# One transformer block on eight cores: reordered first loads, the bias rows split on ScalarE and VectorE, and small changes in the attention and expert stages

## The chip, the cores and the metric

The kernel runs on the 8 cores of one Trainium2 chip, two cores to each of the four batch rows. The metric is the time of one execution in microseconds, taken on the slowest core.

## What is computed

Attention with a block mask, a layer norm, a mixture of 64 experts with a shared MLP, and a second layer norm:

```python
qkv = x @ w_qkv.T + b_qkv                      # 16 heads of 16, blocks of 128 tokens
scores = einsum('bhqd,bhkd->bhqk', q * scale, k) + mask
x = layernorm(x + softmax(scores) @ v @ w_out.T + b_out)
probs = softmax(x @ router_w + router_b); tw, ti = top_k(probs, 8); tw /= tw.sum()
routed = sum over 64 experts of tw * (silu(x @ W1 + B1) @ W2 + B2)
shared = sum over 2 MLPs of silu(x @ SW1 + SB1) @ SW2 + SB2
out = layernorm(x + routed + shared)
```

In the mask a block sees itself and the one global block, and the global block sees all. Each core computes 512 of the 1024 tokens of its batch row (half of the global block and three or four blocks of its own) against all 1024 keys.

## The kernel before, in words

**Precision.** Every fp32 operand of a product is split into two fp16 parts: ScalarE writes the high part (a scaled copy), VectorE the low part (scaled value less the high part), and TensorE multiplies high by high, low by high and high by low. `input_high` and `input_low` do this for the inputs, `qk_high` and `qk_low` for queries and keys, `split_group` (GpSimd, expert weight groups 0 to 5) and `weight_high` and `weight_low` (the last four groups) for the expert weights.

**First loads.** SyncE issues, on one queue and in this order: attention weights of the first contraction half (`wa`, 256 KB), x of that half (`xk`, 512 KB), the bias rows (two copies of 10.5 KB, after VectorE has zeroed `braw`), weights and x of the second half, router weights, `b2` and `hidden_bias` (the three small inputs, one semaphore `s_small`), the value and output weights (512 KB), and expert weight groups 0 and 1 (`graw`, 1 MB each). ScalarE runs the eight `input_high` steps as loads land, then waits for all three small inputs (`s_small` at 48), writes their high parts (L468, L469), and only then `qk_high` of the six projections (L457). GpSimd splits the bias rows (L397 to L401). VectorE runs the eight `input_low` (L609), the two small lows (L620, L622) and six `qk_low` (L615).

**Stacks and maxima.** Queries and keys are spread over partitions by DMAs inside SBUF (`stack_keys`, `stack_queries`, L339), issued by SyncE, GpSimd and ScalarE. For four quads of heads there are twelve "maxima" each: TensorE multiplies queries by keys into one of three ring banks (L978, L981), VectorE reduces the bank to its maximum (L642). `max_rows` (L650 to L658) turns a quad's maxima into rows that are subtracted from the scores. Between the maxima TensorE also does 16 `half_values` (the value projection, placed by `VALUES_AFTER`).

**Scores.** The same loop runs 24 steps (six to a quad): `scores(n)` (L1021, L1033), an exponential on ScalarE (L492), and every second step `sum_values` (L1046). A finished quad is copied out of its one PSUM bank (`SUMS`) to `oacc` by ScalarE (L500), transposed by TensorE (`output_back`, L997) and normalized by VectorE (`normalize`, L670, L672). `BACK_STEP` places that at steps 10, 16 and 22 for quads 0 to 2, `FEATURE_STEP` places the transposes of the first two quads' result (`features`, L1006) at step 18. `attention_halves` (L679, L681) splits the latter. All of VectorE's work on the ring runs in the order of `ring_entries`; the sequence of TensorE in a step is ring entries, then scores, then `sum_values`.

**Last quad and first layer norm.** TensorE begins the output projection, transposes the last quad (L1114), VectorE normalizes it (L700), TensorE transposes again (L1120), ScalarE and VectorE write the high and low parts (L512, L705), the projection ends, and the layer norm follows: statistics (L717, L720), square root (L519), scale (L521, L729).

**Experts.** 40 chunks of 128 hidden units: 8 shared, 32 routed. `up`, SiLU on ScalarE, for routed chunks a multiplication by the gate row of its two experts on VectorE (`gated`, L756), `down`. For the first `PE_GATES` = 8 routed chunks TensorE makes the gate rows by a product with `pick` (L1187); for the others the gates go to HBM and come back spread over the partitions, four chunks to a pair of 512 KB DMAs into one of four `spread` tiles (L382).

Of the kernel before, what the change touches and what calls it, by code (L numbers as in the profile page):

```python
# [11 lines left out]
def post_ln_block_kernel(  # L12
# [43 lines left out]
    PE_GATES = 8  # L56
# [20 lines left out]
    VALUES_AFTER = [0, 0, 0, 0, 0, 0, 2, 4, 4, 6, 8, 8, 10, 12, 14, 16]  # L77
# [29 lines left out]
    BACK_STEP = {q: (q + 1) * STEPS + BACK_LAG for q in range(NQ - 1)}  # L107
# [43 lines left out]
    with ctx:  # L151
# [88 lines left out]
        s_blo = sem("bias_rows_loaded")  # L240
# [7 lines left out]
        s_bstep = sem("bias_split_steps")  # L248
# [17 lines left out]
        s_pv, s_oacc = sem("values_summed"), sem("quad_output_copied")  # L266
        s_rc = sem("reciprocal_sums_ready")
# [43 lines left out]
        VALUE_STEP, OUT_STEP = 6, 7  # L311

# [35 lines left out]
        def _(sp):  # L348
            for n, (is_weight, k, cols) in enumerate(INPUT_LOADS):
                dst, src = (wa, w_attn) if is_weight else (xk, x_keys)  # L350
                sp.dma_start(dst[:, k, cols], src[:, k, cols]).then_inc(s_in[n], 16)
                if n == 1:
                    sp.wait_ge(s_bzero, 1)
                    for j in range(2):
                        sp.dma_start(braw[64 * j:64 * j + 2, :], bias_rows).then_inc(s_blo, 16)
# [11 lines left out]
            stack_queries(sp, 3, s_stk[3])  # L367

# [22 lines left out]
        def _(pool):  # L391
# [3 lines left out]
            def split_bias(cols, n):  # L395

                pool.tensor_scalar(braw[:, cols], braw[:, cols], SW, 1.0, ALU.mult, ALU.mult).then_inc(s_bstep, 1)  # L397
                pool.wait_ge(s_bstep, 3 * n + 1)
                pool.tensor_scalar(bpair[:, cols], braw[:, cols], 1.0, 1.0, ALU.mult, ALU.mult).then_inc(s_bstep, 1)
                pool.wait_ge(s_bstep, 3 * n + 2)  # L400
# [928 lines left out]
```

## Time and profile before

| | us |
|---|---|
| median of 3 runs (195.81 to 215.53) | 197.15 |
| profiled execution, its own time | 195.31 |
| profiled execution, span of the slowest core | 193.5 |
| spans of the 8 cores | 191.2 to 193.5 |

The span runs from the first to the last instruction of a core; 1.8 us of the execution's time lie outside it. Granted TensorE clock: 0.992 to 1.000 of full speed on all cores. PE (TensorE) is busy for 174.4 us, DVE (VectorE) 128.2, ACT (ScalarE) 108.1, POOL (GpSimd) 75.1. Times in the rows are us from the span's start, unless marked ns.

### The profile page before, as it was taken

Reading aid. Unit: us, or ns where it says so; the run is one execution under the profiler, and the core shown is the slowest. Engines: PE = TensorE matmul, PEld = TensorE weight load, DVE = VectorE, ACT = ScalarE, POOL = GpSimd, SP = SyncE. Lnnn points to the kernel's source line nnn. Section 1 sums busy time; section 2 is a strip of 40 time slices with the busy share of each in tenths; the row PEclk is TensorE's granted clock in tenths of the full one; section 3 lists DMA queues with packets and bytes.
Section 4 is the critical chain, followed back from the end, with each engine's and each line's share of the span. In section 5 each row is a group of like instructions: output and inputs, shape, how many; then the busy total and the mean of one; then the engine's idle time right before and its main releaser. Section 6 shows DMA issues by size and latency. Waiting matters only on the chain.

```text
span 193.5 us, 4650 instructions; the slowest of 8 cores (191.2 to 193.5 us)
## 1 busy us (share of the span) xinstructions
PE 174.4 (90%) x1924; PEld 116.2 (60%) x1924; DVE 128.2 (66%) x251; ACT 108.1 (56%) x171; POOL 75.1 (39%) x100
## 2 busy tenths in 40 slices
PE   4889987885989898899999999999999999999990
PEld 1234764554556567676766666666656766666780
DVE  6399799894888316697354565897788444555473
ACT  3174441855476664599464656676686444444542
POOL 8195999998999999950000000000000000000000
PEclk9999999999999999999999999999999999999998
DMA  6896594055232231405016999917919000000003
GB/s 101 229 375 229 114 264 98 3 186 169 86 119 107 71 152 37 183 15 205 0 27 112 224 211 212 276 58 231 204 25 196 0 3 0 0 0 3 0 0 108
DMA packets 7916, 22.42 MB, mean 116 GB/s; under 512 B 1076, under 2 KB 1940, under 8 KB 6616
## 3 DMA queue, kind: packets, MB, share of 16 engines
q1 hardware_dynamic: 6552, 14.95, 31.1%
q0 software_dynamic: 1200, 6.98, 10.6%
q8 instruction: 15, 0.25, 0.5%
q10 hardware_dynamic: 144, 0.20, 0.5%
q14 instruction: 5, 0.04, 0.1%
HBM read 19.11 MB, written 0.66 MB: 102 GB/s over the span
## 4 chain that ended last, share of the span: by engine, by line
PE 73%; DVE 14%; DMA 4%; issue 4%; ACT 3%; DVEq 0%; SPq 0%; ACTq 0%
PE ps L875 56%; DVE mx L642 6%; PE ps L1046 4%; DMA xk<-x_keys 4%; PE ps L978 2%; DVE xl L609 2%; PE ps L884 2%; DVE gx L642 1%; PE ps L1021 1%; PE ps L1033 1%; DVE wal L609 1%; PE ps L1187 1%; DVE rows L658 1%; PE ps L981 1%; ACT L519 1%
## 5 line engine op out<-in xcount | busy, mean ns | idle before, releaser
L875 PE MATMUL ps<-gh,probs 128*128 128x256 f16 x320 | 54.4, 273 | 0.0
L875 PE MATMUL ps<-xh,gh 128*128 128x512 f16 (+1 forms) x172 | 47.8, 364 | 0.7 <-ACT xh L504 0.7
L535 ACT ACTIVATE wa<-ps,bcol 128x512 f32<-128x512 f32 x40 | 27.3, 686 | 34.1 <-PE ps L875 34.1
L875 PE MATMUL ps<-gl,probs 128*128 128x256 f16 x160 | 43.6, 273 | 0.0
L875 PEld LDWEIGHTS ps<-gh,probs 128*128 128x128 f16 x320 | 31.3, 98 | 11.3
L492 ACT ACTIVATE probs<-ps 128x1024 f32<-128x1024 f32 (+1 forms) x24 | 22.4, 954 | 11.3 <-PE ps L1033 11.1
L433 POOL TENSOR_TENSOR gl<-graw,gh 128x512 f16<-128x512 f32 x24 | 27.0, 1151 | 0.0
L875 PE MATMUL ps<-xh,gl 128*128 128x512 f16 (+1 forms) x86 | 24.3, 364 | 0.0
L642 DVE TENSOR_REDUCE mx<-ps 128x2 f32<-128x512 f32 x32 | 20.4, 686 | 4.9 <-PE ps L978 4.4
L875 PEld LDWEIGHTS ps<-xh,gh 128*128 128x128 f16 x172 | 16.6, 98 | 11.2 <-ACT xh L504 1.2
L761 DVE TENSOR_TENSOR probs<-xk,probs 128x512 f16<-128x512 f32 x32 | 21.9, 684 | 0.1
L546 ACT ACTIVATE probs<-xk 128x512 f16<-128x512 f32 x32 | 19.9, 623 | 3.2 <-DVE xk L756 3.2
L875 PEld LDWEIGHTS ps<-gl,probs 128*128 128x128 f16 x160 | 15.7, 98 | 1.8
L425 POOL TENSOR_SCALAR graw<-graw 128x512 f32<-128x512 f32 x24 | 14.2, 619 | 0.6 <-DMA graw<-w_ffn 0.4
L1046 PE MATMUL ps<-probs,vs 128*17 128x64 f32 (+2 forms) x352 | 12.2, 274 | 2.4 <-issue 1.7
L428 POOL TENSOR_SCALAR gh<-graw 128x512 f16<-128x512 f32 x24 | 14.2, 612 | 0.0
L875 PEld LDWEIGHTS ps<-xh,gl 128*128 128x128 f16 x86 | 8.4, 98 | 8.9
L756 DVE TENSOR_TENSOR xk<-wa,ps 128x512 f32<-128x512 f32 x8 | 5.5, 689 | 11.9 <-PE ps L1187 11.9
L770 DVE SCALAR_TENSOR_TENSOR gl<-graw,gh 128x512 f16<-128x512 f32 x16 | 10.9, 683 | 0.0
L756 DVE TENSOR_TENSOR xk<-wa,last_spread 128x512 f32<-128x512 f32 x8 | 5.5, 693 | 8.1 <-ACT wa L535 8.1
L756 DVE TENSOR_TENSOR xk<-wa,ks 128x512 f32<-128x512 f32 x8 | 5.5, 692 | 7.5 <-ACT wa L535 7.5
L558 ACT ACTIVATE gh<-graw 128x512 f16<-128x512 f32 x16 | 9.9, 616 | 0.0
(159 smaller groups left out, 265.7 us busy)
## 6 DMA issues: line engine op xcount, KB each, us to landing
graw<-w_ffn POOLq DMA_DIRECT2D x6, 1024.0 KB, 6.0
graw<-w_ffn SPq DMA_DIRECT2D x4, 1024.0 KB, 9.2
qs<-gate_rows SPq DMA_DIRECT2D x4, 512.0 KB, 7.2
last_spread<-gate_rows SPq DMA_DIRECT2D x4, 512.0 KB, 9.3
ks<-gate_rows SPq DMA_DIRECT2D x4, 512.0 KB, 16.9
xk<-x_keys SPq DMA_DIRECT2D x2, 512.0 KB, 7.7
wa<-w_attn SPq DMA_DIRECT2D x2, 256.0 KB, 5.1
wa<-w_attn SPq DMA_DIRECT2D x1, 512.0 KB, 7.2
```

The costliest lines, as they stand in the source:

```text
L425: pool.tensor_scalar(src[:, cols], src[:, cols], SW, 1.0, ALU.mult, ALU.mult).then_inc(s_split, 1)
L428: pool.tensor_scalar(high[:, cols], src[:, cols], 1.0, 1.0, ALU.mult, ALU.mult).then_inc(s_split, 1)
L433: pool.tensor_tensor(low[:, cols], src[:, cols], high[:, cols], ALU.subtract).then_inc(s_split, 1)
L492: act.activation(probs[unit % 2][:, 2 * c:2 * c + 2, 0:w], ps[:, score_bank(n, 0):score_bank(n, 0) + 2, 0:w], ACT.Exp, scale=HD**-0.5 / SQ ...
L535: act.activation(hs[c % 4], ps[:, c % U_BANKS, :], ACT.Silu, bias=bcol[:, c:c + 1], scale=1.0 / (SX * SW)).then_inc(s_silu, 1)
L546: act.activation(hh[c % 4], hc[c % 4], ACT.Copy).then_inc(s_hh, 1)
L642: dve.reduce_max(dst, src, axis=AX.X).then_inc(s_free, 1)
L756: dve.tensor_tensor(hc[c % 4], hs[c % 4], gates, ALU.mult).then_inc(s_hc, 1)
L761: dve.tensor_tensor(hl[c % 4], hc[c % 4], hh[c % 4], ALU.subtract).then_inc(s_hl, 1)
L770: dve.scalar_tensor_tensor(low, raw, SW, high, ALU.mult, ALU.subtract).then_inc(s_wlow, 1)
L875: last = pe.matmul(dst, s, m, start=start and n == 0, stop=stop and n == len(terms) - 1, skip_group_check=skip)
L1046: last = pe.matmul(ps[32 * g:32 * g + HD + 1, SUMS, dst:dst + w], vs[:, i, 4 * q + g, :], probs[unit % 2][:, g, src:src + w], start=u == 0 ...
```

## The change

- x of the first contraction half is issued by ScalarE on its own queue. SyncE's order becomes: first weights, first part of the bias rows (512 columns), second weights, second part (832 columns), second x, value and output weights, router weights, `b2`, expert group 0, then `hidden_bias`, then its stacks, and only then expert group 1.
- The bias rows are split like the inputs: high part on ScalarE (`bias_high`), low part on VectorE (`bias_low`). GpSimd no longer does it, and starts on the expert weights only when all input lows and the small lows are there.
- The small lows on VectorE come after the third `qk_low` and not before the first.
- `VALUES_AFTER` has three `half_values` ahead of the first maxima and not six.
- `BACK_STEP` of quad 1 goes from 16 to 19, `FEATURE_STEP` from 18 to 21. VectorE, and not ScalarE, copies quad 2 to `oacc`. ScalarE copies the last quad in two halves with a semaphore step each.
- VectorE writes the second `last_features_low` before the statistics of the first two tiles.
- `PE_GATES` is 4: TensorE makes four gate rows, and the DMAs spread seven groups of four.

```diff
-    PE_GATES = 8
+    PE_GATES = 4
-    VALUES_AFTER = [0, 0, 0, 0, 0, 0, 2, 4, 4, 6, 8, 8, 10, 12, 14, 16]
+    VALUES_AFTER = [0, 0, 0, 2, 2, 4, 4, 6, 6, 8, 8, 10, 10, 12, 14, 16]
-    BACK_STEP = {q: (q + 1) * STEPS + BACK_LAG for q in range(NQ - 1)}
+    BACK_STEP = {0: STEPS + BACK_LAG, 1: 3 * STEPS + 1, 2: 3 * STEPS + BACK_LAG}
...
         @block.sync
+            def load_bias(n):
+                cols = BIAS_SPLITS[n]
+                sp.wait_ge(s_bzero, n + 1)
+                for j in range(2):
+                    sp.dma_start(braw[64 * j:64 * j + 2, cols], bias_rows[:, cols]).then_inc(s_blo[n], 16)
...
-                if n == 3:
-                    sp.dma_start(rwraw, router_w).then_inc(s_small, 16)
-                    sp.dma_start(b2raw, b2).then_inc(s_small, 16)
-                    sp.dma_start(bcol[:, :], hidden_bias).then_inc(s_small, 16)
-            for g in range(2):
-                sp.dma_start(graw[g][:, :], w_ffn[g, :, :]).then_inc(s_early[g], 16)
+                if n in (0, 2):
+                    load_bias(n // 2)
+            sp.dma_start(rwraw, router_w).then_inc(s_small, 16)
+            sp.dma_start(b2raw, b2).then_inc(s_small, 16)
+            sp.dma_start(graw[0][:, :], w_ffn[0, :, :]).then_inc(s_early[0], 16)
+            sp.dma_start(bcol[:, :], hidden_bias).then_inc(s_small, 16)
...
             stack_queries(sp, 3, s_stk[3])
+            sp.dma_start(graw[1][:, :], w_ffn[1, :, :]).then_inc(s_early[1], 16)
...
         @block.gpsimd
-            split_bias(slice(0, B_OUT), 0)
-            split_bias(slice(B_OUT, BW), 1)
...
+            pool.wait_ge(s_low, OUT_STEP + 1)
+            pool.wait_ge(s_sml, 2)
             for g in range(POOL_GROUPS):
                 split_group(g)
...
         @block.scalar
+            def bias_high(n):
+                act.wait_ge(s_blo[n], 2 * 16)
+                cols = BIAS_SPLITS[n]
+                act.activation(bpair[:, cols], braw[:, cols], ACT.Copy, scale=SW).then_inc(s_bhigh, 1)
+            act.dma_start(xk[:, 0, :], x_keys[:, 0, :]).then_inc(s_in[1], 16)
             for step in range(OUT_STEP + 1):
+                if step == VALUE_STEP:
+                    bias_high(1)
                 input_high(step)
+                if step == 0:
+                    bias_high(0)
             act.wait_ge(s_small, 3 * 16)
...
+            act.wait_ge(s_pv, NQ * UNITS)
+            act.wait_ge(s_ring, ring_index("back", 1) + 1)
+            for h in range(2):
+                act.activation(oacc[1][:, HALF_TOKS[h]], ps[:, SUMS, HALF_TOKS[h]], ACT.Copy).then_inc(s_last_oacc, 1)
...
         @block.vector
+            input_low(0)
+            bias_low(0)
+            for step in range(1, VALUE_STEP):
                 input_low(step)
+            bias_low(1)
+            for step in range(VALUE_STEP, OUT_STEP + 1):
+                input_low(step)
+            for n in range(3):
+                qk_low(n)
             small_lows()
-            for n in range(6):
+            for n in range(3, 6):
                 qk_low(n)
...
                     normalize(q, r)
+                    if q == 1:
+                        dve.wait_ge(s_pv, (NQ - 1) * UNITS)
+                        dve.tensor_copy(oacc[0], ps[:, SUMS, :]).then_inc(s_oacc, 1)
...
             last_features_low(0)
+            last_features_low(1)
```

## Rows read from the trace of the kernel before

**Rows 1.** The chain that ended last, shares by engine.
```profile
PE 73%; DVE 14%; DMA 4%; issue 4%; ACT 3%; DVEq 0%; SPq 0%; ACTq 0%
```

**Rows 2.** Spans of two of the cores.
```profile
core 2: 193.5 us, clock 0.996
core 5: 193.1 us, clock 0.997
```

**Rows 3.** The chain in order of time, core 2, first stretch: start, length, what.
```profile
1.19 7.69 DMA xk<-x_keys
...
9.57 2.23 DVE xl L609 x2
```

**Rows 4.** Timeline of DVE, core 2: start, us, engine, line, operation, count [idle before].
```profile
5.72 0.63 DVE L609 SCALAR_TENSOR_TENSOR wal<-wa,wah 128x512 f16<-128x512 f32 x1
...
19.93 0.67 DVE L615 SCALAR_TENSOR_TENSOR xk<-ps,xk 128x512 f16<-128x512 f32 x1
...
23.53 2.48 DVE L642 TENSOR_REDUCE mx<-ps 128x2 f32<-128x512 f32 x4 [1.14 <-PE ps L978]
```

**Rows 5.** Timeline of POOL, core 2: the last step of the bias split.
```profile
15.53 1.59 POOL L401 TENSOR_TENSOR bpair<-braw,bpair 64x576 f16<-64x576 f32 x1
```

**Rows 6.** Timeline of SP, cores 2 and 5: issue of the first expert groups.
```profile
6.34 1.40 SPq L361 DMA_DIRECT2D graw<-w_ffn  x2
...
7.99 1.25 SPq L361 DMA_DIRECT2D graw<-w_ffn  x2
```

**Rows 7.** DMA issues: hidden bias and group 0 on core 2, group 0 on core 5.
```profile
bcol<-hidden_bias SPq DMA_DIRECT2D x1, 20.0 KB, 7.2
...
graw<-w_ffn SPq DMA_DIRECT2D x1, 1024.0 KB, 10.0
...
graw<-w_ffn SPq DMA_DIRECT2D x1, 1024.0 KB, 10.6
```

**Rows 8.** Timeline of ACT, core 5: from the small highs to the third projection.
```profile
16.47 0.29 ACT L468 ACTIVATE rwh<-probs 128x128 f16<-128x128 f32 x1
...
17.93 0.59 ACT L457 ACTIVATE xk<-ps 128x512 f16<-128x512 f32 x1
```

**Rows 9.** Timeline of DVE, core 5: third low part, first maxima.
```profile
19.27 0.67 DVE L615 SCALAR_TENSOR_TENSOR xk<-ps,xk 128x512 f16<-128x512 f32 x1
...
23.59 2.48 DVE L642 TENSOR_REDUCE mx<-ps 128x2 f32<-128x512 f32 x4 [1.85 <-PE ps L978]
```

**Rows 10.** Timeline of PE, cores 2 and 5: the wait inside one sum of values.
```profile
46.45 0.29 PE L1046 MATMUL ps<-probs,vs 128*17 128x64 f32 x4 [1.73 <-issue]
...
46.08 0.29 PE L1046 MATMUL ps<-probs,vs 128*17 128x64 f32 x4 [1.31 <-issue]
```

**Rows 11.** Core 2: POOL's issue of group 2; DMA packets from 44.1 to 45.2.
```profile
38.35 0.62 POOL L393 DMA_DIRECT2D graw<-w_ffn  x1
...
q8 instruction: 1, 0.02, 5.3%
q0 software_dynamic: 3, 0.00, 0.2%
```

**Rows 12.** Timeline of PE, core 2: last quad's first sum, third quad's transposes.
```profile
67.19 1.05 PE L1046 MATMUL ps<-probs,vs 128*17 128x512 f32 x8 [0.38 <-ACT braw L500]
68.17 0.66 PE L997 MATMUL ps<-ident,braw 128*128 128x128 f32 x4
```

**Rows 13.** Timeline of DVE, core 2: high and low of the first features.
```profile
64.06 0.69 DVE L679 TENSOR_SCALAR kh<-ps 128x512 f16<-128x512 f32 x1 [0.81 <-PE ps L1006]
64.79 0.69 DVE L681 SCALAR_TENSOR_TENSOR kh<-ps,kh 128x512 f16<-128x512 f32 x1
```

**Rows 14.** Core 2, first layer norm: table load and square root on ACT, DVE's low.
```profile
75.44 1.28 ACT L519 ACT_TABLE_LOAD   x1
76.73 0.29 ACT L519 ACTIVATE std<-mv,eps 128x2 f32<-128x2 f32 x1
...
76.54 0.39 DVE L705 SCALAR_TENSOR_TENSOR kh<-ps,kh 128x256 f16<-128x256 f32 x1
```

**Rows 15.** Core 2, chain in time: one gate row product; DMA issues from 100.65 on.
```profile
102.62 0.22 PE ps L1187
...
qs<-gate_rows SPq DMA_DIRECT2D x2, 512.0 KB, 7.6
```

**Rows 16.** Timeline of DVE, core 2: the fifth routed chunk's gating.
```profile
115.10 0.69 DVE L756 TENSOR_TENSOR xk<-wa,ps 128x512 f32<-128x512 f32 x1 [0.93 <-PE ps L1187]
```

More of the change, by code:

```diff
@@ L239, in post_ln_block_kernel @@
         s_bzero = sem("bias_rows_zeroed")
-        s_blo = sem("bias_rows_loaded")
+        s_blo = [sem(f"bias_rows_loaded{n}") for n in range(2)]
         s_in = [sem(f"inputs_loaded{n}") for n in range(5)]
@@ L348, in _ @@
         def _(sp):
-            for n, (is_weight, k, cols) in enumerate(INPUT_LOADS):
[L350 to L355, printed above, removed]
-                if n == 3:
-                    sp.dma_start(rwraw, router_w).then_inc(s_small, 16)
-                    sp.dma_start(b2raw, b2).then_inc(s_small, 16)
-                    sp.dma_start(bcol[:, :], hidden_bias).then_inc(s_small, 16)
-            for g in range(2):
-                sp.dma_start(graw[g][:, :], w_ffn[g, :, :]).then_inc(s_early[g], 16)
+            def load_bias(n):
[3 more added lines that the diff above has]
+                    sp.dma_start(braw[64 * j:64 * j + 2, cols], bias_rows[:, cols]).then_inc(s_blo[n], 16)
+            for n, (is_weight, k, cols) in enumerate(INPUT_LOADS):
+                if n != 1:
+                    dst, src = (wa, w_attn) if is_weight else (xk, x_keys)
+                    sp.dma_start(dst[:, k, cols], src[:, k, cols]).then_inc(s_in[n], 16)
+                if n in (0, 2):
[4 more added lines that the diff above has]
+            sp.dma_start(bcol[:, :], hidden_bias).then_inc(s_small, 16)
             sp.wait_ge(s_pool, 1)
@@ L494, in _ @@
                                scale=HD**-0.5 / SQ**2).then_inc(s_exp, 1)
[L495 to L496 removed]
+                done = q - 1 if s == 1 else -1
+                if 0 <= done < 2:
                     act.wait_ge(s_pv, (done + 1) * UNITS)
[L498 to L499 removed]
                     act.activation(oacc[done % 2], ps[:, SUMS, :], ACT.Copy).then_inc(s_oacc, 1)
+            act.wait_ge(s_pv, NQ * UNITS)
+            act.wait_ge(s_ring, ring_index("back", 1) + 1)
+            for h in range(2):
+                act.activation(oacc[1][:, HALF_TOKS[h]], ps[:, SUMS, HALF_TOKS[h]], ACT.Copy).then_inc(s_last_oacc, 1)
             def y_high(h):
@@ L623, in small_lows, with bias_low @@
                     .then_inc(s_sml, 1)
-            for step in range(OUT_STEP + 1):
-                input_low(step)
+            def bias_low(n):
+                cols = BIAS_SPLITS[n]
+                dve.wait_ge(s_bhigh, n + 1)
+                dve.scalar_tensor_tensor(bpair[HALF:128, cols], braw[HALF:128, cols], SW, bpair[HALF:128, cols],
+                                         ALU.mult, ALU.subtract).then_inc(s_blow, 1)
+            input_low(0)
+            bias_low(0)
+            for step in range(1, VALUE_STEP):
+                input_low(step)
+            bias_low(1)
[3 more added lines that the diff above has]
+                qk_low(n)
             small_lows()
-            for n in range(6):
+            for n in range(3, 6):
                 qk_low(n)
@@ L736, in build_pick @@
             def build_pick(n):
-                cols = slice(16 * n, 16 * n + 16)
+                width = 2 * PE_GATES
+                cols = slice(width * n, width * n + width)
                 dve.wait_ge(s_sel, 1)
-                dve.tensor_copy(pick[:, 1024 * n:1024 * n + 1024].rearrange("p (e m) -> p e m", m=HALF),
-                                sel[:, cols].unsqueeze(2).to_broadcast([128, 16, HALF])).then_inc(s_pick, 1)
+                dve.tensor_copy(pick[:, HALF * width * n:HALF * width * (n + 1)].rearrange("p (e m) -> p e m", m=HALF),
+                                sel[:, cols].unsqueeze(2).to_broadcast([128, width, HALF])).then_inc(s_pick, 1)
             dve.tensor_tensor(sel[:, :], ident[:, 0:2 * PE_GATES], ident[:, HALF:HALF + 2 * PE_GATES], ALU.add)\
```

29 lines of the change are left out of this document (9 added, 20 removed).

## The prediction

> **What bounds the kernel now.** I read the page's chain by engine first: 73% of the span is TensorE, 14% VectorE, 4% DMA [rows 1]. So the experts' stage is TensorE's own speed, and what a reordering can win lies ahead of it. Then the spans by core: the result is the slowest core, so two kinds count, core 2 and core 5 [rows 2].
>
> Next, the chain in order of time. Core 2 waits for x until 1.19 + 7.69 = 8.88, then VectorE's low parts are the chain: two take 2.23, 1.1 each [rows 3], while the same operation took 0.63 before GpSimd's bias split ran [rows 4]; that split lasts until 15.53 + 1.59 = 17.1 [rows 5]. The third projection's low part is done at 19.93 + 0.67 = 20.60, and the first maxima start at 23.53 [rows 4], 2.93 later (GpSimd's stack DMA and a product). On core 5 the third low part is done at 19.94 and the maxima start at 23.59 [rows 9], 3.65 later. From there to the layer norm VectorE's maxima and TensorE's short products alternate, with one wait that nothing in the profile explains: TensorE stands for 1.73 on core 2 and 1.31 on core 5 in the middle of a sum of values, charged to "issue" [rows 10].
>
> **The change, part by part.**
>
> *First loads.* What decides here is not x and not the bias. ScalarE waits for all three small inputs ahead of its first projection part, and `hidden_bias` is now issued behind the 1 MB of group 0. Do small transfers overtake? The 20 KB of `hidden_bias` took 7.2 from issue to landing [rows 7], so they waited for what was issued ahead. I therefore let it land where group 0 landed before: core 2, 6.34 + 10.0 = 16.3; core 5, 7.99 + 10.6 = 18.6 [rows 6, 7]; the bytes ahead are the same, only their order differs. x is issued at 0.74, ScalarE's first slot, where it stood at 1.19, so the stream gains 0.45 on core 2 (15.9). On core 5 I take 0.6 (18.0), as group 1 is no longer in flight beside it; bounds 18.6 (no gain) and 17.4 (twice the gain).
>
> The Trainium skill, "DMA: Bandwidth & Descriptors", section "Issuing engines are not separate DMA queues", says that DMAs of all issuers run on the same 16 engines and that several issuers save only the issue time. By that rule x's second queue is worth the 0.45 and no more; if it were worth more, rival B would be likelier than I make it.
>
> From the landing to the third high part takes (17.93 + 0.59) - 16.47 = 2.05 [rows 8], then 0.05 + 0.67 for the low part [rows 9]: 2.8. Core 2: 15.9 + 2.8 = 18.7 against 20.60, and 2.93 behind it as before: the maxima start 1.9 earlier. Core 5: 18.0 + 2.8 = 20.8 against 19.94, 0.85 later. Its 3.65 to the first maxima shrinks towards core 2's 2.93, since the stacks no longer queue behind group 1: -0.7. Sum for core 5: +0.15, bounds -1.0 and +1.3. The bias steps (a high and a low part of 512 columns at 0.6 each, one of 832 columns at about 1.0) lie in waits for x and for the small inputs. The three `half_values` moved behind the maxima stand under VectorE's reductions (four in 2.48 [rows 4]); they cost nothing while a pair of reductions takes longer than two of them. Small lows behind the third low part: 0.
>
> *The wait inside the sum.* Just as it ends on core 2, the DMA engines move one packet of the instruction queue (44.1 to 45.2), and the expert load that GpSimd issued at 38.35 is down to its last 3 packets [rows 11]. I read it as code for TensorE held up behind that 1 MB. After the change GpSimd's second group waits for group 1, issued behind SyncE's last stack; I put it 1 to 2 later against TensorE's place on core 5 and 2 to 3 later on core 2, so that the code is asked for before the load moves. I take all of the 1.73 on core 2 and half of the 1.31, 0.65, on core 5. Bounds for core 5: -1.31, and +0.4 if the wait grows to core 2's.
>
> *Third and fourth quad.* The first two quads' features ended at 64.06 [rows 13]; without them the next scores start some 0.7 earlier. But until quad 2's transposes at 68.17 [rows 12] TensorE now also does quad 1's transposes (0.66, as quad 2's), in place of its wait of 0.38 for ScalarE's copy, and the features come just ahead: VectorE's two halves, 0.69 + 0.69 [rows 13], must empty their bank first. That works out 0.1 later. The last quad's copy in halves hides behind a projection already begun: 0. In the layer norm the square root starts at 76.73, directly behind its table load (75.44 + 1.28 [rows 14]). The second low part (0.39) stood behind the statistics and now stands ahead: it waits for ScalarE, so the statistics end 0.2 later, and with them the root. Term: +0.3; bounds -0.7 (only the earlier scores count) and +0.6.
>
> *Gate rows.* Four products fewer at 0.22 on TensorE's chain [rows 15]: -0.87. The gates that replace them are issued from 100.65 and land 7.6 later (median of the pair, about 109 [rows 15]); the fifth routed chunk used its gate at 115.10 [rows 16], so 5 or more are in hand. Bounds -0.87 and 0. `pick` and its cast are shorter beside a busy TensorE: 0. Group 1 and with it GpSimd's split end 1 to 2 later, far ahead of use: 0.
>
> *Sum.* Core 2: 193.5 - 1.9 - 1.73 + 0.3 - 0.87 = 189.3. Core 5: 193.1 + 0.15 - 0.65 + 0.3 - 0.87 = 192.0, now the slowest. So the span falls by 1.5, and the profiled execution's 195.31 to 193.8. The timed runs lay higher than that execution: the lowest by 0.5, the median by 1.84. I add the 0.5: 194.3.
>
> **Rivals.**
>
> *A, slower: the small inputs come later than group 0 did.* One mechanism, ScalarE's wait for `hidden_bias`. For it: the order in SyncE's queue, and core 5's late group 0. Against: the same bytes ahead, and a sibling core with less in flight. Price: if the landing is 18.6 or later on core 5 and nothing of the 3.65 is won, the maxima start 1.5 later with 18.6 + 2.8 = 21.4 against 19.94; if then the wait inside the sum stays, core 5 goes to 193.1 + 1.5 + 0.3 - 0.87 = 194.0, and with that wait at core 2's size to 194.4: 0.9 over the span before, 196.2 on the profiled base, 196.7 as timed. It decides from a landing of 18.8 on (18.1 if nothing of the 3.65 is won), with the wait inside the sum as before.
>
> *B, a larger gain: the small inputs are no stop.* If `hidden_bias` lands with the value weights, ScalarE's L468 follows these directly, as it did at 16.47 on core 5 [rows 8], less 0.45 for x and about as much because the small inputs no longer stand ahead: 15.6, and 15.6 + 2.8 = 18.4 against 19.94, 1.5 earlier. With the 0.7 of the stacks and all of the 1.31 core 5 goes to 193.1 - 1.5 - 0.7 - 1.31 + 0.3 - 0.87 = 189.0. A core that had no wait inside the sum wins 1.3 less, so I put the slowest at 189.9: span -3.6, time 191.7, as timed 192.2. For it: in rows 7 a landing is that of the last engine to finish. Against: the 7.2 for 20 KB.
>
> *C, it does not do what it says:* the wait inside the sum stays as long and the first maxima gain only on cores that are not the slowest. Core 5: 193.1 + 0.15 + 0.3 - 0.87 = 192.7; -0.8, 194.5 on the base, 195.0 as timed.
>
> **How the numbers follow.** Forecast 0.45, A 0.1, B 0.25, C 0.2. A measurement of this kernel tells about 2% (3.9) from no change. The forecast is -0.8%, A +0.5%, C -0.4%, all within 2%; B is -1.8%, and with bounds on its better side it passes 2%. So faster 0.2 (most of B, a little of the forecast), slower 0.05 (A with bounds added), the same 0.75. The range: down to 191.5, beyond B's 192.2 by 0.7; up to 197.2, A's 196.7 and 0.5 more, which also holds the forecast on the median's base (193.8 + 1.84 = 195.6).
>
> **What would show it.** Right: on the slowest core, ScalarE idles ahead of L468 until `hidden_bias` lands, about as late as group 0; the low parts of L609 at 0.63; the wait inside the sum gone on cores like 2; square root 0.2 behind its table load; L1187 four times. Wrong: no idle time ahead of L468 (B), a first-maxima start later than 24.5 on the slowest core (A), or waits of over 0.5 on VectorE for spread gates, which no term allows for.

## The result and the profile after

The change makes no gain but a loss of about 1%. Against the kernel before, its time is 1.0099 [1.0063, 1.0134] times as long: 198.17 us median where 194.3 was forecast, the profiled execution at 196.84. The medians of these runs (198.24 before) show less of the difference than the ratio, which leaves disturbed runs out on both sides.

Line numbers below are those of the kernel after. The spans by core answer to [rows 2]:

```profile
core 0: 192.4 us, clock 0.997
core 1: 195.0 us, clock 0.988
core 2: 194.0 us, clock 0.994
core 3: 194.8 us, clock 0.991
core 4: 191.6 us, clock 0.985
core 5: 192.9 us, clock 0.986
core 6: 194.8 us, clock 0.978
core 7: 192.0 us, clock 0.987
```

Cores 2 and 5, on which the forecast was worked out, end at 194.0 and 192.9 (forecast 189.3 and 192.0); the slowest are now 1, 3 and 6. Core 1's chain answers to [rows 1]; its longest pieces ahead of the maxima stand under it (start, length, what):

```profile
PE 72%; DVE 11%; DMA 5%; issue 3%; ACT 3%; SPq 3%; POOL 1%; DVEq 0%; ACTq 0%
PE ps L899 57%; DVE mx L663 5%; PE ps L1071 4%; DMA bcol<-hidden_bias 4%; PE ps L1003 3%; PE ps L1046 2%; DVE gx L663 1%; PE ps L1058 1%; SPq L363 1%; PE ps L1006 1%; DMA qs<-xk 1%; DVE rows L679 1%; ACT kh L452 1%; PE ps L1022 1%; POOL qs L341 1%
...
8.42 8.59 DMA bcol<-hidden_bias
...
19.75 1.20 POOL qs L341 x2
20.95 1.88 DMA qs<-xk
```

A load of 20 KB is now 4% of the chain: 8.59 us from its issue to its landing at 17.01. To see where the rest went I cut each core's span at five instructions: VectorE's first maxima, the end of its last maxima, TensorE's transposes of the normalized features (L1162), VectorE's first step of the final layer norm, the end. Means of eight cores, in brackets the least and the most:

| stretch | before | after |
|---|---|---|
| start to first maxima | 23.23 [22.10, 23.75] | 23.19 [21.80, 24.50] |
| first to last maxima | 36.68 [35.65, 37.59] | 37.45 [35.71, 39.37] |
| last maxima to transposes | 17.01 [17.00, 17.01] | 17.54 [17.26, 19.45] |
| transposes to last chunk | 107.90 on all | 107.77 [107.03, 110.36] |
| last layer norm | 7.62 [7.43, 7.93] | 7.50 [7.41, 7.94] |

The first maxima do not come earlier. ScalarE stands ahead of L473 on every core, for 1.6 to 3.5, until `hidden_bias` lands 0.1 to 0.2 behind group 0. Core 1 and core 6 (timeline of ScalarE, idle time and what ended it in brackets):

```profile
17.03 0.31 ACT L473 ACTIVATE rwh<-probs 128x128 f16<-128x128 f32 x1 [1.59 <-DMA bcol<-hidden_bias]
...
17.69 0.31 ACT L473 ACTIVATE rwh<-probs 128x128 f16<-128x128 f32 x1 [3.52 <-DMA bcol<-hidden_bias]
```

TensorE then waits 2.2 to 3.9 for the first stacks with nothing else to do, since only three `half_values` stand ahead of the maxima, and on six cores its granted clock falls to 0.5 (1.2 GHz) for 3.4 us, on core 6 for 6.8, between 22 and 29.4 us. In the trace before it is 1.0 (2.4 GHz) there on every core. Windows of core 2, which kept its clock, and of core 1, which did not (busy us and number of instructions by engine, then the granted clock, the DMA engines' share, GB/s):

```profile
core 1: us, PE busy (x) PEld busy (x) DVE busy (x) ACT busy (x) POOL busy (x), PEclk, DMA share, GB/s
18.00:22.00 4.00, 2.18 (x32) 1.69 (x30) 3.83 (x8) 2.57 (x6) 2.25 (x5) 1.00 0.30 72
22.00:28.00 6.00, 4.82 (x54) 3.55 (x54) 3.60 (x7) 0.60 (x1) 5.97 (x12) 0.72 0.86 236
...
core 2: us, PE busy (x) PEld busy (x) DVE busy (x) ACT busy (x) POOL busy (x), PEclk, DMA share, GB/s
18.00:22.00 4.00, 2.17 (x32) 1.68 (x30) 3.81 (x8) 2.00 (x5) 2.81 (x6) 1.00 0.36 87
22.00:28.00 6.00, 5.42 (x79) 3.94 (x80) 4.74 (x9) 0.60 (x1) 5.97 (x12) 1.00 0.90 252
```

In the same 6 us core 1 gets through 54 products and 7 VectorE instructions, core 2 through 79 and 9. The timeline of TensorE on core 1 shows the pace: one set of score products and two `half_values` to the next set.

```profile
23.18 0.61 PE L1003 MATMUL ps<-ks,qs 64*128 64x256 f16 x4 [3.01 <-DMA qs<-xk]
23.73 0.39 PE L899 MATMUL ps<-wah,xh 128*128 128x128 f16 x2
...
25.34 0.61 PE L1003 MATMUL ps<-ks,qs 64*128 64x256 f16 x4
```

At half clock that is 25.34 - 23.18 = 2.16 us, while VectorE's pair of reductions takes 1.24 (four in 2.48 [rows 4]); so TensorE is the slower one until the clock is back near 26.3. Cores 0 and 2, at full clock, need 35.93 and 35.71 from the first to the last maxima; the others 37.08 to 39.37, or 37.1 to 38.1 without the waits charged to "issue" (those shown below, and 0.48 on core 6). That is 1.2 to 2.3 for the clock.

The second loss is in the experts' stage. Six cores need 107.03 to 107.10 there, as forecast; core 0 needs 109.54 and core 2 110.36. Core 2, timelines of VectorE, GpSimd and TensorE, and last core 0's VectorE:

```profile
83.18 4.38 DVE L787 SCALAR_TENSOR_TENSOR probs<-wa,probs 128x512 f16<-128x512 f32 x1 [1.09 <-ACT probs L555]
...
82.53 4.48 POOL L425 TENSOR_TENSOR gl<-graw,gh 128x512 f16<-128x512 f32 x4
...
87.62 0.39 PE L899 MATMUL ps<-gh,probs 128*128 128x256 f16 x2 [3.15 <-DVE probs L787]
...
80.33 5.23 DVE L764 CAST probs<-kl 128x512 f16<-128x512 f32 x1
```

VectorE's first low part of a hidden chunk, 0.69 elsewhere, takes 4.38: it ends half a microsecond after the last of four subtractions that GpSimd runs back to back from 82.53, and TensorE waits 3.15 for it. On core 0 the neighbour step, the cast of `pick` (L764), takes 5.23 in the same way. On the other six cores VectorE is held as well, in the step ahead of that cast (L767, 1.91 to 2.65 long, where it takes 0.16 on cores 0 and 6 of E10), but the low part behind it is then not late for TensorE. GpSimd's last subtractions come that late since it stood waiting for group 1 (waits of GpSimd, core 2):

```profile
POOL graw L417 <- DMA graw<-w_ffn: 3.7, 1, 3.7
```

Group 1 landed at 18.25 to 21.25 before and lands at 32.73 to 36.95 now. Of the waits of [rows 10], charged to "issue", core 2's 1.73 is gone; these are left or new (core 5; core 1, three; core 3):

```profile
46.49 0.29 PE L1071 MATMUL ps<-probs,vs 128*17 128x64 f32 x4 [0.76 <-issue]
...
46.70 0.29 PE L1071 MATMUL ps<-probs,vs 128*17 128x64 f32 x4 [0.48 <-issue]
54.01 0.85 PE L1071 MATMUL ps<-probs,vs 128*17 128x64 f32 x30 [0.50 <-issue]
60.20 0.27 PE L1003 MATMUL ps<-ks,qs 64*128 64x256 f16 x1 [0.88 <-issue]
...
75.85 0.44 PE L1144 MATMUL ps<-ident,kl 128*128 128x128 f32 x2 [1.97 <-issue]
```

### The profile page after: what moved, and what is told of

Same layout as the page of the kernel before. It is cut to its first block, busy times and chain, and to the rows that moved or that the text cites. A ratio compares the mean times of both kernels' runs of the same rounds, so it can differ in the third digit from the quotient of the medians.

```text
span 195.0 us, 4645 instructions; the slowest of 8 cores (191.6 to 195.0 us)
## 1 busy us (share of the span) xinstructions
PE 175.0 (90%) x1920; PEld 116.4 (60%) x1920; DVE 127.9 (66%) x255; ACT 108.3 (56%) x173; POOL 67.4 (35%) x94
## 4 chain that ended last, share of the span: by engine, by line
PE 72%; DVE 11%; DMA 5%; issue 3%; ACT 3%; SPq 3%; POOL 1%; DVEq 0%; ACTq 0%
PE ps L899 57%; DVE mx L663 5%; PE ps L1071 4%; DMA bcol<-hidden_bias 4%; PE ps L1003 3%; PE ps L1046 2%; DVE gx L663 1%; PE ps L1058 1%; SPq L363 1%; PE ps L1006 1%; DMA qs<-xk 1%; DVE rows L679 1%; ACT kh L452 1%; PE ps L1022 1%; POOL qs L341 1%
## 5 line engine op out<-in xcount | busy, mean ns | idle before, releaser
L780 DVE TENSOR_TENSOR xk<-wa,ks 128x512 f32<-128x512 f32 x12 | 8.3, 692 | 8.5 <-ACT wa L542 8.5
L1003 PE MATMUL ps<-ks,qs 64*128 64x256 f16 x64 | 7.0, 288 | 6.6 <-DMA qs<-xk 3.0
L780 DVE TENSOR_TENSOR xk<-wa,qs 128x512 f32<-128x512 f32 x8 | 5.5, 692 | 8.1 <-ACT wa L542 8.1
```

Of the source, the lines that this page charges most:

```text
L780: dve.tensor_tensor(hc[c % 4], hs[c % 4], gates, ALU.mult).then_inc(s_hc, 1)
L1003: last = pe.matmul(ps[:, banks[e], 256 * j:256 * j + 256], qs[head, q, c, TB * t:TB * t + TB], keys, start=True, stop=True)
```

## The experiments

My theory after reading the two traces: three costs follow from the order of SyncE's queue and from the three moved `half_values`. ScalarE waits for `hidden_bias`; TensorE, idle behind that, falls to half clock; and group 1, now last, makes GpSimd's split end beside VectorE's first hidden chunks. The rivals were that one of the three is all, or that code waits or another part of the change hold the time. A table of all runs stands at the end of this section.

**E1: `hidden_bias` ahead of group 0.**

```diff
-sp.dma_start(graw[0][:, :], w_ffn[0, :, :]).then_inc(s_early[0], 16)
 sp.dma_start(bcol[:, :], hidden_bias).then_inc(s_small, 16)
+sp.dma_start(graw[0][:, :], w_ffn[0, :, :]).then_inc(s_early[0], 16)
```

> The changed kernel with hidden_bias issued ahead of expert group 0, nothing else. Theory W+K (ScalarE's wait for hidden_bias makes the first maxima late, and the idle TensorE then loses its clock): the first small high part moves up by 2 or more us, the first maxima start 1.5 to 2.5 us earlier than in the changed kernel on each core, no half-clock stretch after 20 us on most cores, first to last maxima 35.7 to 36.5 us; time 0.98 to 0.99 of the kernel before. Theory T (the moved steps of the third and fourth quad, or the later code loads, are what costs): first maxima earlier, but first to last maxima stays at 37 to 39 us, time within 0.5% of the changed kernel (about 1.01).

Measured: 1.0024 [0.9982, 1.0065]. The first maxima come 1.7 earlier (mean 21.51), without half clock there, and the last maxima end 2.4 earlier in the mean than before the change (57.47 against 59.90). All of it is lost again: every core now waits 0.95 to 3.26 for L787, and on three cores the half clock comes at 85 to 92 instead. Core 0, VectorE and GpSimd:

```profile
81.67 4.49 DVE L787 SCALAR_TENSOR_TENSOR probs<-wa,probs 128x512 f16<-128x512 f32 x1 [1.57 <-ACT probs L555]
...
81.11 4.49 POOL L425 TENSOR_TENSOR gl<-graw,gh 128x512 f16<-128x512 f32 x4
```

Whoever brings the first stage forward meets GpSimd. One cost alone is not the answer.

**E2: the six `half_values` of before ahead of the maxima, and no other edit.**

```diff
-VALUES_AFTER = [0, 0, 0, 2, 2, 4, 4, 6, 6, 8, 8, 10, 10, 12, 14, 16]
+VALUES_AFTER = [0, 0, 0, 0, 0, 0, 2, 4, 4, 6, 8, 8, 10, 12, 14, 16]
```

> The changed kernel with the placement of the value products of the kernel before (six ahead of the first maxima), the wait for hidden_bias left in. Theory K (the clock falls because TensorE has too little to do ahead of the first maxima): three products more fill 1.2 us of the idle 2.2 to 3.9 us; the half-clock stretch is gone on the cores with short waits (2.2 to 3.0 us) and first to last maxima falls to about 36 there; time 0.995 to 1.005 of the kernel before. Theory T: the stretch from first to last maxima stays at 37 to 39 us, time about 1.01.

Measured: 1.0108 [1.0028, 1.0188], as the kernel after and above the 0.995 to 1.005 expected. Near the first maxima half clock is left on two cores of eight and the maxima take 35.98 in the mean, 1.5 less; the experts' stage takes 109.85, 2.1 more. Given back in the same place as in E1.

**E3: the kernel before, with `hidden_bias` issued between groups 0 and 1.**

```diff
-        sp.dma_start(bcol[:, :], hidden_bias).then_inc(s_small, 16)
 for g in range(2):
     sp.dma_start(graw[g][:, :], w_ffn[g, :, :]).then_inc(s_early[g], 16)
+    if g == 0:
+        sp.dma_start(bcol[:, :], hidden_bias).then_inc(s_small, 16)
```

> The kernel before with hidden_bias issued behind expert group 0 as its only change. Theory W: the first small high part follows the landing of group 0 (15 to 18.6 us), the first maxima start 0.5 to 2 us later than before on cores with late loads; time 1.003 to 1.01. If the wait costs nothing by itself: no core's first maxima later by over 0.3 us, time 1.00.

Measured: 1.0079 [1.0036, 1.0122]. That one line, without the rest of the change, costs nearly what the whole change does: L469 (the same step) starts when `hidden_bias` lands, at 15.3 to 18.7, the first maxima start 1.4 later in the mean, and five cores show half clock although six `half_values` stand ahead. In the experts' stage TensorE waits for nothing of GpSimd's, since group 1 stays early; the 108.60 to 109.05 of cores 4 to 7 there go with the third clock value of the last section. Core 3:

```profile
18.50 0.31 ACT L469 ACTIVATE rwh<-probs 128x128 f16<-128x128 f32 x1 [3.22 <-DMA bcol<-hidden_bias]
```

**E4: the kernel after, with ten products of ones that nothing reads, ahead of the maxima.**

```diff
 values_after(0)
+for _ in range(10):
+    pe.matmul(ps[:, 7, :], ones[:, 0:128], ones[:, :], start=True, stop=True)
```

> The changed kernel with ten more 128x512 products of ones into a bank that is written anew later, between the value products and the first maxima; they compute nothing that is used. Theory K: they cost nothing (TensorE waits there for 2.2 us or more), the half-clock stretch is gone on most cores, first to last maxima falls from 37 to 39 us to about 36, time 0.99 to 1.00 of the kernel before. Theory T: first maxima as late as in the changed kernel or up to 0.3 us later and 37 to 39 us to the last, time about 1.01.

Measured: 1.0025 [0.9988, 1.0063]. No core shows half clock, and the maxima take 35.67 to 36.09 on all eight, though they start as late as in the kernel after (23.17). So the idle TensorE is what costs the time there. The gain is taken further on: TensorE waits 1.36 to 2.53 for L787 on three cores, and 0.55 to 1.81, charged to "issue", ahead of its last transposes on five. Core 1, where the kernel after had 0.72:

```profile
22.00:28.00 6.00, 6.00 (x90) 4.47 (x89) 5.41 (x10) 1.98 (x7) 5.97 (x12) 1.00 0.92 260
```

**E5: `hidden_bias` ahead of group 0, and group 1 right behind it, ahead of SyncE's stacks.**

```diff
 sp.dma_start(bcol[:, :], hidden_bias).then_inc(s_small, 16)
+sp.dma_start(graw[0][:, :], w_ffn[0, :, :]).then_inc(s_early[0], 16)
+sp.dma_start(graw[1][:, :], w_ffn[1, :, :]).then_inc(s_early[1], 16)
```

> The changed kernel with hidden_bias ahead of group 0 and group 1 issued right behind it, ahead of SyncE's stacks. Theory P (GpSimd waits 2.6 to 4 us for group 1, so that its last run of four subtractions, which ended at 82.4 to 84.3 us before and ends at 82.7 to 85.9 with hidden_bias moved, meets VectorE's first low part of a hidden chunk, which now comes about 3 us sooner): GpSimd's last run ends at about 80.5 to 82, VectorE's first hidden low part takes 0.7 and not 4.5 us, layer norm to the last chunk takes 107.0 to 107.7 us and not 108 to 113; time 0.98 to 0.987 of the kernel before. Rival D (the stacks queue behind group 1 and the gain of the first maxima goes): first maxima later than 22.5 on the slowest core, time 0.99 to 1.00.

Measured: 0.986 [0.9797, 0.9924], the first kernel whose interval lies below 1. It rests on few executions, and its own stages are not shown; those of E7, which differs from it by one step, stand in the table.

**E6: group 1 early, `hidden_bias` left behind group 0.**

```diff
 sp.dma_start(bcol[:, :], hidden_bias).then_inc(s_small, 16)
+sp.dma_start(graw[1][:, :], w_ffn[1, :, :]).then_inc(s_early[1], 16)
 sp.wait_ge(s_pool, 1)
...
 stack_queries(sp, 3, s_stk[3])
-sp.dma_start(graw[1][:, :], w_ffn[1, :, :]).then_inc(s_early[1], 16)
```

> The changed kernel with group 1 issued ahead of SyncE's stacks, hidden_bias left behind group 0. Theory P with K: layer norm to the last chunk falls to 107.0 to 107.5 us on every core, but the late first maxima and the half-clock stretch (first to last maxima 37 us or more on several cores) stay; time 0.995 to 1.005 of the kernel before. If group 1's place does not matter: cores with 109 to 110 us in the experts' stage as in the changed kernel, time about 1.01.

Measured: 1.0025 [0.999, 1.006]. No wait of TensorE over 0.75 is left in the experts' stage; half clock stays on six cores and the first maxima are late. (The experts' stage stands at 108.09 to 109.66 for another reason, see the last section.)

**E7: E5 with the second low part back behind the statistics.**

```diff
 last_features_low(0)
-last_features_low(1)
...
+if h == 0:
+    last_features_low(1)
```

> As the kernel with hidden_bias and group 1 both early, and the second low part of the last features put back behind the statistics of the first two tiles. If that step costs as the layer norm's rows say: last maxima to the transposes of y falls from 17.27 to 17.0 to 17.15 us; time 0.1% below its neighbour, within the noise. If the step hides something: 17.27 or more.

Measured: 0.993 [0.9885, 0.9976]; its interval overlaps E5's, so the time tells nothing. The profile does: the square root starts 0.02 behind its table load (75.13 against 73.83 + 1.28) where the kernel after has 0.08, and the stretch to the transposes is 17.20 on seven cores instead of 17.26, where 17.0 to 17.15 was expected. Of the 0.25 by which the change lengthens this stretch, the low part is 0.06.

**E8: the kernel before with four gate rows on TensorE, and `pick` narrower to match.**

```diff
-PE_GATES = 8
+PE_GATES = 4
...
-cols = slice(16 * n, 16 * n + 16)
+width = 2 * PE_GATES
+cols = slice(width * n, width * n + width)
```

> The kernel before with four gate rows by TensorE and seven groups spread by DMA as its only change. By the sum in the prediction: layer norm to the last chunk 107.90 - 0.87 = 107.03 us on every core, nothing else moves, time 0.9955 of the kernel before (0.993 to 0.998). If the gates come too late or the DMAs disturb: over 107.3 us.

Measured: 0.9928 [0.9881, 0.9976]: 1.4 us, the interval from 0.5 to 2.3 holds the 0.87 that was forecast. In the profile the stage itself does not show it: it takes 108.22 to 109.66 and not 107.03, on a chip with the third clock value of the last section. The 107.03 stands in E9, E10 and E12.

**E9: E1, and group 1 issued behind SyncE's first query stacks, ahead of the last quad's.**

```diff
 stack_queries(sp, 1, s_stk[1])
+sp.dma_start(graw[1][:, :], w_ffn[1, :, :]).then_inc(s_early[1], 16)
 stack_keys(sp, 3, s_stk[3])
 stack_queries(sp, 3, s_stk[3])
-sp.dma_start(graw[1][:, :], w_ffn[1, :, :]).then_inc(s_early[1], 16)
```

> The kernel after, with hidden_bias ahead of group 0 and group 1 issued on SP behind its first query stacks, ahead of the last quad's. Theory (two costs: TensorE's clock behind the late first maxima, and GpSimd's last split beside VectorE's first hidden halves): hidden_bias early gives first maxima at 20.5 to 22.5 us without a stretch at half clock; group 1 lands at 20 to 27 instead of 32 to 35, GpSimd does not wait for it, and TensorE has no wait over 0.8 us in the experts' stage: ratio 0.98 to 0.99. Rival (the experts' wait comes from the earlier first maxima alone, whatever GpSimd does): 1 to 3 us of waits in the experts' stage remain and the ratio is 0.997 to 1.005.

Measured: 1.0112 [1.0052, 1.0172], which neither expected. The experts' stage is clean (107.03 on all cores), but the last quad's query stacks now queue behind the 1 MB, and TensorE waits for them in the middle of the maxima and comes out of the wait at half clock on all eight cores. Waits of TensorE, core 4, and SyncE's queue there:

```profile
PE ps L1003 <- DMA qs<-xk: 5.8, 1, 5.8
...
19.46 1.83 SPq L341 DMA_DIRECT2D qs<-xk  x3
21.33 0.80 SPq L371 DMA_DIRECT2D graw<-w_ffn  x1
22.18 3.66 SPq L341 DMA_DIRECT2D ks<-kh  x2
...
26.53 2.27 SPq L341 DMA_DIRECT2D qs<-xk  x3
```

Since the experts' stage also begins later here, this run does not tell whether GpSimd's place or the stage's own start matters; E10 and E11 do.

**E10: E5 with the six `half_values` of before.**

```diff
-VALUES_AFTER = [0, 0, 0, 2, 2, 4, 4, 6, 6, 8, 8, 10, 10, 12, 14, 16]
+VALUES_AFTER = [0, 0, 0, 0, 0, 0, 2, 4, 4, 6, 8, 8, 10, 12, 14, 16]
```

> The kernel after with hidden_bias ahead of group 0, group 1 early, and the six half_values of the kernel before ahead of the first maxima. If the place of half_values costs something only where TensorE stands idle before the first maxima, little is left to gain here, since hidden_bias no longer holds ScalarE: ratio 0.982 to 0.99, as with group 1 and hidden_bias early alone (0.986). If three half_values ahead are better in themselves, 0.99 to 1.0; if the half clock still cost 1 us there, 0.975 to 0.982.

Measured: 0.9881 [0.9833, 0.9929], 194.01 us median. Against E5 the place of `half_values` makes no difference that can be measured once `hidden_bias` is early; half clock for 3.4 us is still left on three cores, near 24 us. Four gate rows alone give 0.7% (E8) of the 1.2% here; as the two intervals overlap, what the reordered loads add to them is not told. All eight cores need 107.03 or 107.04 in the experts' stage; on core 6 GpSimd's last subtractions end at 76.97 + 4.50 = 81.47, just ahead of the cast of `pick`, which takes 0.43 where core 0 of the kernel after needed 5.23:

```profile
76.97 4.50 POOL L425 TENSOR_TENSOR gl<-graw,gh 128x512 f16<-128x512 f32 x4
...
81.87 0.43 DVE L764 CAST probs<-kl 128x512 f16<-128x512 f32 x1
```

**E11: E5 with GpSimd's split delayed by two memsets that nothing reads.**

```diff
+for n in range(2):
+    pool.memset(last_spread[:, :], 0.0).then_inc(s_pool, 1)
+    pool.wait_ge(s_pool, 4 + n)
 for g in range(POOL_GROUPS):
     split_group(g)
```

> The kernel after with hidden_bias ahead of group 0 and group 1 early (0.986 in an earlier run), and two memsets of 128x2048 on GpSimd ahead of its split, some 3.5 us, which nothing reads. Theory (GpSimd's last four subtractions beside VectorE's first hidden low parts are the second cost): the last run of subtractions ends 3 to 4 us later, at 84.5 to 88, VectorE's first low part takes 3 to 5 us, TensorE waits 1 to 4 us for it on most cores, and the ratio goes back up to 0.995 to 1.01. Rival (the gain came from the loads, not from when GpSimd ends): no such wait, ratio 0.983 to 0.99.

Measured: 1.0061 [1.0013, 1.0109], against 0.986 without the memsets, and 0.9881 for E10 on the same chip. Six cores wait 2.2 to 2.9 for VectorE's low part (L790 here); five of these six then show half clock near 86 us, and their experts' stage takes 109.6 to 111.7. The two cores whose maxima ended late (61.40 and 63.98) have no such wait and 107.03. Core 0, VectorE, GpSimd and the wait of TensorE:

```profile
82.57 3.89 DVE L790 SCALAR_TENSOR_TENSOR probs<-wa,probs 128x512 f16<-128x512 f32 x1 [1.58 <-ACT probs L558]
...
81.42 4.49 POOL L425 TENSOR_TENSOR gl<-graw,gh 128x512 f16<-128x512 f32 x4
...
PE ps L902 <- DVE probs L790: 2.7, 1, 2.7
```

So a delay of GpSimd's split, which is off every chain, costs some 2%. Not all of that need be the collision, as the memsets also move GpSimd's loads, and the slowest core of this trace, core 5, is one of the two without the wait: it takes 41.26 between the maxima, with half clock at 23 and at 60.6 and a wait of 1.70 charged to "issue" while a load of GpSimd's is under way. The six cores with the wait end at 192.6 to 194.6, where E10's eight end at 189.2 to 191.6.

**E12: E6 with the ten products of E4, the wait for `hidden_bias` left.**

```diff
 values_after(0)
+for _ in range(10):
+    pe.matmul(ps[:, 7, :], ones[:, 0:128], ones[:, :], start=True, stop=True)
```

> The kernel after with hidden_bias left behind group 0, group 1 early, and ten products of ones (128x512, their bank is not read) ahead of the first maxima: each of the two costs is taken away, the wait of ScalarE stays. Theory: no stretch at half clock, first to last maxima 35.7 to 36.2 us, no wait of TensorE over 0.8 us in the experts' stage, ratio 0.985 to 0.993 (the predicted 194.3 over 197.15 is 0.986), where each of the two alone gave 1.0025. Rival (a third cost holds the time): ratio 0.998 to 1.005.

Measured: 1.0001 [0.9961, 1.0041]. The theory missed: the experts' stage takes 107.03 or 107.04, and still there is no gain, as the first maxima start at 24.67. Nor is the half clock gone everywhere: cores 4 and 6 show it between 24 and 29 us and take 37.44 and 37.40 from the first to the last maxima (mean of all 36.24). On cores 0 and 3 the ten products end after the stacks have landed, so the late start could have been theirs; E13 is to tell.

**E13: E10 with `hidden_bias` back behind group 0.**

```diff
-sp.dma_start(bcol[:, :], hidden_bias).then_inc(s_small, 16)
 sp.dma_start(graw[0][:, :], w_ffn[0, :, :]).then_inc(s_early[0], 16)
+sp.dma_start(bcol[:, :], hidden_bias).then_inc(s_small, 16)
```

> The best kernel so far (hidden_bias ahead of group 0, group 1 early, six half_values ahead; 0.988) with one line back behind group 0: hidden_bias. Theory (ScalarE's wait for hidden_bias is a cost of its own, the largest of three): its first step behind the small inputs starts when hidden_bias lands, at 15 to 18.5 instead of 12.7 to 14.8, the first maxima start 1.5 to 2.5 later, at 23 to 25.5, and the time rises by 1.5 to 2.5: ratio 0.996 to 1.002. Rival (the filling products of the run before delayed the maxima, and the place of hidden_bias is worth little once the other two costs are gone): first maxima at 21.5 to 23.5, ratio 0.985 to 0.993.

Measured: 0.9995 [0.9958, 1.0031], the theory's number, from one line. `hidden_bias` lands at 16.88 in the mean (13.64 in E10), and the first maxima start 1.5 later in the mean (23.86, from 22.37 to 26.95, against 22.34). These 1.5 us are 0.8%, the ratio moved by 1.1%. E13 ran on another chip than E10, and its cores 0 to 3 show the third clock value of the last section and take 107.88 to 108.04 in the experts' stage, so some of the rest may be the chip's. The slowest core, core 2, had x late too and starts at 26.95, 3.7 behind E10's latest. Its ScalarE:

```profile
15.50 1.15 ACT L446 ACTIVATE wah<-wa 128x512 f16<-128x512 f32 x2
20.14 0.31 ACT L473 ACTIVATE rwh<-probs 128x128 f16<-128x128 f32 x1 [3.49 <-DMA bcol<-hidden_bias]
```

In E10 the same step on the same core follows its predecessor at 13.27 without a wait.

| run | ratio to before | first maxima | first to last maxima | experts | slowest span |
|---|---|---|---|---|---|
| after | 1.0099 | 23.19 | 37.45 | 107.77 | 195.0 |
| E1 | 1.0024 | 21.51 | 35.96 | 110.22 | 195.3 |
| E2 | 1.0108 | 22.92 | 35.98 | 109.85 | 196.4 |
| E3 | 1.0079 | 24.59 | 36.92 | 108.36 | 196.4 |
| E4 | 1.0025 | 23.17 | 35.77 | 108.32 | 195.1 |
| E5 | 0.986 | - | - | - | - |
| E6 | 1.0025 | 23.44 | 37.12 | 108.89 | 196.3 |
| E7 | 0.993 | 22.80 | 36.62 | 108.95 | 194.2 |
| E8 | 0.9928 | 23.10 | 36.27 | 108.96 | 194.5 |
| E9 | 1.0112 | 21.21 | 41.94 | 107.03 | 196.4 |
| E10 | 0.9881 | 22.34 | 36.44 | 107.04 | 191.6 |
| E11 | 1.0061 | 22.01 | 37.00 | 110.03 | 195.8 |
| E12 | 1.0001 | 24.67 | 36.24 | 107.03 | 194.1 |
| E13 | 0.9995 | 23.86 | 36.52 | 107.50 | 196.2 |

(Means of eight cores in the middle columns; the experts' stage of E2 to E4, E6 to E8 and E13 holds the third clock value of the last section on some cores.) The costs do not add up one by one: what E1, E2 and E4 gain ahead of the layer norm is lost again behind it. From the fast side two are clear: putting `hidden_bias` back takes the ratio from 0.9881 to 0.9995 (E10 to E13), delaying GpSimd from 0.986 to 1.0061 (E5 to E11). The cost of the clock is shown from the slow side alone (E4). From that side, removing one of the three costs gives 1.0024 or 1.0025 (E1, E4, E6), or nothing (E2).

## Why the prediction was wrong, by its own steps

**ScalarE's wait for `hidden_bias`: right in kind, missed in size.** The landing was forecast at 15.9 on core 2 and 18.0 on core 5; it is 16.44 and 16.39, directly behind group 0, which lands 0.45 sooner than before in the mean of the eight cores (16.32 against 16.77). From the landing to the third low part it is 3.04, forecast 2.8. The rest, "2.93 behind it as before", failed: it is 3.59 on core 2 and 3.57 to 3.83 on all. Of the three transfers of its first query stack GpSimd issues two when the high part is there and the third behind the low part. Before, it stood 0.40 for the low part; now that is done at 19.48, while the first two are being issued, and the stack follows GpSimd's own issuing. GpSimd on core 2, before and after:

```profile
20.89 0.51 POOL L339 DMA_DIRECT2D qs<-xk  x1 [0.40 <-DVE xk L615]
...
19.18 1.71 POOL L341 DMA_DIRECT2D qs<-xk  x3 [14.14 <-ACT kh L452]
```

So core 2's term is 23.07 - 23.53 = -0.46 instead of -1.9, core 5's -0.51 instead of +0.15. Core 6 stood outside the working: it had `hidden_bias` at 11.96 before and has it at 17.67 now, and starts 0.89 later. Two cores did not stand for eight. The price of the wait itself was somewhat high: forecast and rival B differ by it in core 5's first maxima by 0.15 + 1.5 + 0.7 = 2.35, and between E10 and E13 they move by 1.5 in the mean.

**"They cost nothing while a pair of reductions takes longer than two of them": wrong.** This was said of the moved `half_values` with TensorE at full clock. The prediction did not ask what TensorE does in their place. It stands idle, and at half clock a pair's worth of its work takes 2.16 against VectorE's 1.24. E4 shows the size: 37.45 against 35.77 in the mean, of which the waits charged to "issue" are 0.4. The Trainium skill, "TensorE: Matmul & The Clock Gate", section "What's actually happening", says that the throttled clock is the default state and that activity releases the throttle. The traces agree in kind; how long an idle time it takes they do not settle, as cores 0 and 2 waited 2.4 and kept their clock while core 7 waited 2.2 and lost it.

**The wait inside the sum: right where it was looked at.** All of core 2's 1.73 is gone, in the order that was forecast: the packet of the instruction queue moves at 40.5, ahead of GpSimd's issue of group 2 at 41.33, where it moved at 44.2, behind the issue at 38.35 [rows 11]. Core 5 keeps 0.76, forecast 0.65. But waits charged to "issue" turn up elsewhere: 0.50 and 0.88 more on core 1, 1.97 at L1144 on core 3. In the 8 us around core 3's wait the queue of instructions moves two packets beside GpSimd's load of 1 MB, as in [rows 11]. That code waits for that load remains argued: no run changed one of them alone.

**Third and fourth quad, and the layer norm, +0.3: measured +0.26**, with its parts the other way round. From the last maxima to the table load it was 75.44 - 61.12 = 14.32 and is 73.29 - 58.78 = 14.51, 0.19 later, forecast 0.1; the root's delay was forecast at 0.2 and is 0.07, which E7 confirms. The rows that answer to [rows 14], core 2:

```profile
73.29 1.28 ACT L526 ACT_TABLE_LOAD   x1
74.65 0.30 ACT L526 ACTIVATE std<-mv,eps 128x2 f32<-128x2 f32 x1
```

**Gate rows, -0.87: right.** 107.90 on all cores before, 107.03 or 107.04 on five of the eight cores after.

**"Group 1 and with it GpSimd's split end 1 to 2 later, far ahead of use: 0": wrong twice.** Its first use as a weight was far off, but the split's own accesses were not asked about, though the prediction had read the like in [rows 3, 4]: 1.1 for a low part beside GpSimd's bias split, 0.63 ahead of it. (That reading held: the low parts now take 0.69, or 1.29 for two, but they lie ahead of the wait for `hidden_bias`.) Before, GpSimd's last four subtractions ran at 79.80 to 84.29 on core 2 and VectorE's first hidden low part began at 85.26: nearly a microsecond of room, which 1 to 2 later would already have used up. The collision itself stood in that trace: L743, the step that is L767 now, is held until the subtractions end. VectorE and GpSimd, core 2 before:

```profile
82.67 1.66 DVE L743 TENSOR_TENSOR kl<-ident 128x16 f32<-128x16 f32 x1
...
79.80 4.49 POOL L433 TENSOR_TENSOR gl<-graw,gh 128x512 f16<-128x512 f32 x4
```

GpSimd waited 3.7 and came 2.7 later, VectorE came 2.1 earlier (83.18), and the price was 3.15. The Trainium skill, "SBUF — State Buffer", section "Who interferes with whom", says that a VectorE instruction with two inputs in SBUF contends with a GpSimd instruction that reads SBUF, and, of VectorE's two-port modes, that whoever issues first gets the shared pair for the whole instruction. The traces agree that they contend: 4.38 against 0.69 for the low part, which has both inputs in SBUF. If VectorE were held for one instruction of GpSimd's at a time, one subtraction, 4.48 / 4 = 1.12 us, would be the most (an estimate from the four); the trace shows it held through the rest of four, and the measurement decides.

**The sum.** Forecast and measurement part most on the slowest core, core 1: +0.36 to the first maxima (23.88 against 23.52), +2.87 between the maxima, +0.26, -0.80, together +2.7 over its 192.3. Nearly all is the half clock and the new waits. Core 2 ends 4.7 over its 189.3: 1.4 of that lies ahead of the first maxima, 3.3 in the experts' stage. That core 5 ends only 0.9 over its 192.0 is in part luck: it gains 0.66 more than forecast to the first maxima and loses 0.93 between the maxima, where a gain of 0.65 was forecast. Of the rivals, A named the wait for `hidden_bias` as the danger, and its time (196.7) was nearest, but by a landing of 18.8 that no core shows (latest 17.67); B's condition, small inputs that are no stop, is E1's, and even there it brought no gain over the kernel before until group 1 was early too (E5); C's is not seen.

## What to carry to other kernels

Ask of work that is moved off a wait what the engine does there instead: an idle TensorE can come out of the wait at half clock and turn a hidden stage into the bound. Ask of a transfer or a split with slack not only when its result is needed but what it runs beside when it slips; delaying a few microseconds of GpSimd's work into VectorE's cost some 2% here with both off the path until then. And check the smallest load that an engine waits for: 20 KB behind 1 MB made the first maxima 1.4 to 1.5 us later here (E3, E13).

## What the runs showed of the hardware that was not expected

GpSimd's back-to-back subtractions hold VectorE for several instructions, and not two-input operations alone: the cast of `pick`, one input, took 5.23 on core 0 of the kernel after and 0.43 in E10.

The granted clock shows a third value, 0.81, in the runs of some chips: for 5 to 15 us around 15 and again around 90 us in E6 to E8, which shared a chip, and for 4 to 15 us on some cores of E1 to E4, E11 and E13. E6, core 4 (windows):

```profile
80.00:88.00 8.00, 8.00 (x83) 6.11 (x84) 6.45 (x13) 7.50 (x11) 2.89 (x4) 1.00 0.35 133
90.00:104.00 14.00, 14.00 (x84) 8.97 (x82) 5.32 (x10) 6.32 (x12) 0.00 (x0) 0.81 0.25 61
106.00:114.00 8.00, 8.00 (x60) 5.78 (x59) 4.40 (x8) 4.84 (x8) 0.00 (x0) 1.00 1.06 214
```

There the experts' stage is 109.65 on four cores and 108.1 to 108.3 on the other four, in E6 and E7 alike, with no wait over 0.75 to explain it; 107.03 is what it takes at 1.00. Such a stage is compared with that of another chip only after a look at the clock. The Trainium skill, "TensorE: Matmul & The Clock Gate", section "Seeing it yourself", tells of a limit that takes a die to 13/16 when three of its cores run dense products and holds it while the load lasts. The level agrees. That a whole die shows it agrees for cores 4 to 7 of E6 and E7, which have it for 15.1 us together; elsewhere two cores have it, as only 6 and 7 in E1. The hold does not agree, since TensorE is as busy from 106 to 114 at 1.00 as from 90 to 104 at 0.81.
